# Two attention layers of a 12-layer kernel: group loops written out, output projection of each half phase moved among the score rows of the next

## What was changed

All four compute engines' group loops become Python loops, so each group's instructions are written out and their waits compare with constants; the load queue keeps its loop. The output projection leaves the end of its half phase: TensorE does tile t of it ahead of score row t (t = 0 to 3) of the next half phase, and VectorE adds that tile to x just ahead of the maximum of the same row. After the last half phase of a layer it is done by itself. The high and low parts of the output weights are made during the first half phase's score steps instead of at the phase's start, and the turning of the last token tile comes ahead of score row 1 instead of after it.

```diff
         def chunks_after(self, u, q):
             early = EARLY.get(self.m.kind, 1)
-            return [self.m.ch + u - 1] if self.qt and q == 0 and 1 <= u <= early else []
+            if q or not 1 <= u <= early:
+                return []
+            return [(self.m.ch if self.qt else self.m.ch - early) + u - 1]
 ...
-                with pool.Fori(0, m.groups) as g:
+                for g in range(m.groups):
 ...
-                with act.Fori(0, m.groups) as g:
+                for g in range(m.groups):
 ...  (VectorE)
+                        elif ph.units:
+                            dve.wait_ge(ph.sem("o_lo"), ph.units)
 ...
-                    maximum(0, 0)
-                    maximum(0, 1)
-                    turned(HT - 1)
-                    for row in range(1, AHEAD[qt]):
-                        if row > 1:
-                            maximum(row // HT, row % HT)
+                    for row in range(AHEAD[qt]):
+                        if before and row < HT:
+                            add(before, row)
+                        if row == 1:
+                            turned(HT - 1)
+                        maximum(row // HT, row % HT)
                         if row and c.kind == ATT3:
                             inverse(row - 1)
 ...
-                with dve.Fori(0, m.groups) as g:
-                    dve.wait_ge(sem("x_ready"), g * TT + c.xb)
-                    phase(g, 0)
-                    phase(g, 1)
+                before = None
+                for g in range(m.groups):
+                    for qt in range(2):
+                        phase(g, qt, before)
+                        before = Phase(c, g, qt)
+                for t in range(HT):
+                    add(before, t)
 ...  (TensorE)
+                def out_project(ph, t):
+                    first = 2 if c.kind == ATT3 else 1
+                    if t == 0:
+                        pe.wait_ge(ph.sem("o_lo"), ph.units + m.heads if c.kind == ATT3 else ph.no + 1)
+                        if ph.qt == 0:
+                            for i in range(first, m.ch):
+                                ready_(ph, i)
+                    if t >= 2:
+                        pe.wait_ge(sem("x_ready"), ph.x + (t - 1))
+                    n = m.heads if c.kind == ATT3 else 1
+                    for h in range(n):
+                        w = part_(ph, first + h // 3, (h % 3) * D, (h % 3 + 1) * D)
+                        ins = mm3(Y[:, 2 + t % 2, :], m.o_hi[...], m.o_lo[...], *w, h == 0, h == n - 1)
+                    ins.then_inc(ph.sem("wo"), 1)
 ...
-                    for row in range(2):
-                        pe.wait_ge(ph.sem("k_out"), ph.tiles + row + 1)
-                        ...
-                        scores(0, row)
-                    turned(HT - 1)
+                    for row in range(AHEAD[qt]):
+                        if before and row < HT:
+                            out_project(before, row)
+                        if row == 1:
+                            turned(HT - 1)
+                        seen = min(row + 1, HT)
+                        pe.wait_ge(ph.sem("k_out"), ph.tiles + seen)
+                        ...
+                        scores(row // HT, row % HT)
 ...
-                    if qt == 0:
-                        project(Phase(c, g, 1), 0)
-                    elif not last:
-                        begin(Phase(c, g, 0, later=1))
-                    pe.wait_ge(ph.sem("o_lo"), ph.units + m.heads if c.kind == ATT3 else ph.no + 1)
-                    ...
-                    for t in range(HT):
-                        ...  (the four tiles, as in out_project)
+                    if after and after.qt:
+                        project(after, 0)
+                    elif after:
+                        begin(after)
 
                 begin(Phase(c, 0, 0))
-                with pe.Fori(0, m.groups - 1) as g:
-                    phase(g, 0)
-                    phase(g, 1)
-                phase(m.groups - 1, 0)
-                phase(m.groups - 1, 1, last=True)
+                phases = [Phase(c, g, qt) for g in range(m.groups) for qt in range(2)]
+                for before, ph, after in zip([None] + phases, phases, phases[1:] + [None]):
+                    phase(ph.g, ph.qt, before, after)
+                for t in range(HT):
+                    out_project(phases[-1], t)
+                out_projected(phases[-1])
```

More of the change, by code:

```diff
@@ L628, in lo @@
                         split_lo(ph.chunk + i, (c.cb + i) % 2, w_hi=m.w_hi, w_lo=m.w_lo, to=ph.w_slot(i))
-                    if qt == 0 and c.kind == ATT1:
-                        lo(1)
                     if c.kind == ATT3:
@@ L638, in phase @@
                                 .then_inc(ph.sem("rot"), 1)
-                        if qt == 0:
-                            lo(2)
-                            lo(3)
                     else:
@@ L907, in out_hi @@
                         nc.scalar.activation(m.o_hi[:, u, :], m.o_raw, ACT.Copy).then_inc(ph.sem("o_hi"), 1)
-                    if qt == 0 and c.kind == ATT1:
-                        hi(1)
                     proj, turned = (project1, turned1) if c.kind == ATT1 else (project3, turned3)
@@ L915, in phase @@
                         turned(t)
-                        if c.kind == ATT3 and qt == 0 and t < 2:
-                            hi(2 + t)
                     exponent(0, 0)
@@ L1276, in attention, with phase @@
                     dve.wait_ge(sem("aux"), c.aux)
-                def phase(g, qt):
+                def phase(g, qt, before):
                     ph = Phase(c, g, qt)
@@ L1412, in phase, with add @@
                     out_lo(m.heads - 1)
-                    for t in range(HT):
-                        dve.wait_ge(ph.sem("wo"), ph.no * HT + (t + 1))
-                        xs = x[:, qt * HT + t, :]
-                        nc.vector.tensor_tensor(xs, Y[:, 2 + t % 2, :], xs, ALU.add).then_inc(sem("x_ready"), 1)
-                with dve.Fori(0, m.groups) as g:
-                    dve.wait_ge(sem("x_ready"), g * TT + c.xb)
-                    phase(g, 0)
-                    phase(g, 1)
+                def add(ph, t):
+                    if t == 0:
+                        dve.wait_ge(sem("x_ready"), max(c.xb, ph.x - HT))
+                    dve.wait_ge(ph.sem("wo"), ph.no * HT + (t + 1))
+                    xs = x[:, ph.qt * HT + t, :]
+                    nc.vector.tensor_tensor(xs, Y[:, 2 + t % 2, :], xs, ALU.add).then_inc(sem("x_ready"), 1)
+                before = None
[5 more added lines that the diff above has]
+                    add(before, t)
                 xc[0] += TT * m.groups
@@ L1785, in begin, with free, out_projected, phase @@
                     project(ph, 0)
-                def phase(g, qt, last=False):
+                def free(count):
+                    for _ in range(count):
+                        for part in "ab":
+                            pe.sem_inc(sem(f"w_free_{part}"), 1)
+                def out_project(ph, t):
+                    first = 2 if c.kind == ATT3 else 1
+                    if t == 0:
+                        pe.wait_ge(ph.sem("o_lo"), ph.units + m.heads if c.kind == ATT3 else ph.no + 1)
[7 more added lines that the diff above has]
+                        w = part_(ph, first + h // 3, (h % 3) * D, (h % 3 + 1) * D)
+                        ins = mm3(Y[:, 2 + t % 2, :], m.o_hi[:, h, t * P:(t + 1) * P], m.o_lo[:, h, t * P:(t + 1) * P], *w, h == 0, h == n - 1)
+                    ins.then_inc(ph.sem("wo"), 1)
+                def out_projected(ph):
+                    if ph.qt:
+                        pe.wait_ge(ph.sem("wo"), ph.no * HT + HT)
+                        free(m.ch - (2 if c.kind == ATT3 else 1))
+                def phase(g, qt, before, after):
                     ph = Phase(c, g, qt)
[L1790 to L1794, removed]
                     def turned(t):
@@ L1881, in phase @@
                         turned(t)
-                    for row in range(2):
-                        pe.wait_ge(ph.sem("k_out"), ph.tiles + row + 1)
+                    for row in range(AHEAD[qt]):
[5 more added lines that the diff above has]
+                        pe.wait_ge(ph.sem("k_out"), ph.tiles + seen)
                         if c.kind == ATT1:
-                            pe.wait_ge(ph.sem("q_out"), ph.tiles + row + 1)
+                            pe.wait_ge(ph.sem("q_out"), ph.tiles + seen)
                         pe.wait_ge(ph.sem("v_lo"), ph.tiles + HT - 1 + ph.row_bank(row) // 2)
-                        scores(0, row)
-                    turned(HT - 1)
-                    pe.wait_ge(ph.sem("proj"), ph.tiles + HT)
+                        scores(row // HT, row % HT)
+                    if before:
+                        out_projected(before)
                     if qt:
+                        pe.wait_ge(ph.sem("proj"), ph.tiles + HT)
                         free(2 if c.kind == ATT3 else 1)
```

(20 more changed lines are left out.)

## The computation

```python
x = x + _L1_attn_ref(_layernorm(x), Wq, bq, Wk, bk, Wv, bv, Wo, bo)
...
x = x + _L3_attn_ref(_layernorm(x), Wq, Wk, Wv, Wo)

def _L3_attn_ref(x, Wq, Wk, Wv, Wo):
    q, k, v = heads(x @ Wq.T), heads(x @ Wk.T), heads(x @ Wv.T)
    q = q * cos + _rotate_half(q) * sin
    k = k * cos + _rotate_half(k) * sin
    scores = jnp.einsum('bkgtd,bksd->bkgts', q, k) / math.sqrt(128)
    attn = softmax(where(causal, scores, -inf))
    out = jnp.einsum('bkgts,bksd->bkgtd', attn, v)
    return out @ Wo.T
# _L1_attn_ref: the same without rotation, with biases on q, k, v and the output
```

## Where the time went without the edit

| | |
|---|---|
| three runs | 3508.3, 3509.88, 3517.13 us |
| span of the profiled execution | 3516.9 us (the run of 3517.13 us is the one beside it) |
| TensorE (PE) busy | 3066.8 us, 87% of the span |
| VectorE (DVE), ScalarE (ACT), GpSimd (POOL) busy | 1968.2, 1434.8, 949.9 us |
| TensorE granted clock, whole span | 0.920 of full speed |
| A1, 840 to 1612 us | TensorE busy 714.41 of 772 us, granted clock 0.90 |
| A3, 2166 to 3416 us | TensorE busy 1111.41 of 1250 us, granted clock 0.96 |

### Profiler output for the unedited kernel

The page is one execution under the profiler, slowest core; times in us unless marked ns, Lnnn a source line. Parts: engine busy times, 40 slices in busy tenths (PEclk is TensorE's granted clock), DMA queues, the critical chain, the costliest instruction groups (busy, mean ns, idle before and its releaser), DMA issues. The chain is left out here.

```text
span 3516.9 us, 44922 instructions
## 1 busy us (share of the span) xinstructions
PE 3066.8 (87%) x15312; PEld 2484.3 (71%) x15312; DVE 1968.2 (56%) x3459; ACT 1434.8 (41%) x2968; POOL 949.9 (27%) x750
## 2 busy tenths in 40 slices
PE   7999999997989999998666667989888898989877
PEld 6787778776766767677455456777777777777765
DVE  3544334456666667576445536656556566656562
ACT  3333333333555656463223223434344444434341
POOL 4454445443111111113022032313222322313222
PEclk9999999998998989889778688999999999999998
DMA  3222222221000000002111121000000001000001
GB/s 114 84 98 90 90 90 94 85 93 48 10 11 1 20 1 10 1 1 75 49 45 36 40 69 51 19 19 19 19 19 19 23 15 37 15 23 19 19 25 51
DMA packets 30149, 144.91 MB, mean 41 GB/s; under 512 B 4176, under 2 KB 4560, under 8 KB 29920
## 3 DMA queue, kind: packets, MB, share of 16 engines
q1 hardware_dynamic: 29920, 141.95, 12.1%
HBM read 139.85 MB, written 2.10 MB: 40 GB/s over the span
## 5 line engine op out<-in xcount | busy, mean ns | idle before, releaser
L547 POOL TENSOR_TENSOR w_lo<-raw,w_hi 128x1024 fp32r<-128x1024 f32 (+1 forms) x292 | 579.1, 1995 | 794.8 <-ACT w_hi L693 623.2
L1363 DVE TENSOR_TENSOR a_pt_lo<-Y,a_pt_hi 128x512 fp32r<-128x512 f32 (+3 forms) x768 | 422.9, 555 | 175.2 <-ACT a_pt_hi L895 168.9
L895 ACT ACTIVATE a_pt_hi<-Y 128x512 fp32r<-128x512 f32 (+3 forms) x768 | 373.9, 491 | 323.3 <-PE Y L1854 315.2
L1344 DVE TENSOR_REDUCE a_nmax<-W 128x1 f32<-128x128 f32 (+7 forms) x512 | 383.3, 753 | 112.2 <-PE W L1835 108.4
L887 ACT ACTIVATE a_prob<-W,a_nmax 128x128 f32<-128x128 f32 (+7 forms) x512 | 378.6, 739 | 116.5 <-DVE a_nmax L1344 112.3
L1854 PE MATMUL Y<-ident,a_prob 128*128 128x128 f32 x2304 | 404.0, 287 | 7.8 <-DVE a_prob L1355 7.3
L693 ACT ACTIVATE w_hi<-raw 128x1024 fp32r<-128x1024 f32 (+1 forms) x260 | 214.8, 843 | 323.5 <-PE Y L350 125.8
L348 PE MATMUL W<-w_hi,xt_hi 128*128 128x512 f32 (+1 forms) x704 | 258.6, 367 | 62.0 <-issue 43.7
L1854 PEld LDWEIGHTS Y<-ident,a_prob 128*128 128x128 f32 x2304 | 276.5, 146 | 40.4 <-DVE a_prob L1355 8.4
L637 POOL TENSOR_TENSOR a_rot<-a_rot,a_by_sin 128x640 f32<-128x640 f32 x64 | 100.1, 1564 | 713.7 <-DVE a_by_sin L1325 713.7
L348 PE MATMUL W<-xt_hi,w_hi 128*128 128x512 f32 (+1 forms) x672 | 267.5, 398 | 18.4 <-issue 7.5
(11 more groups left out here) (291 smaller groups left out, 7103.5 us busy)
## 6 DMA issues: line engine op xcount, KB each, us to landing
raw<-in_weights SPq DMA_DIRECT2D x170, 768.0 KB, 4.2
x<-in_x SPq DMA_DIRECT2D x2, 1024.0 KB, 7.2
out<-x SPq DMA_DIRECT2D x1, 2048.0 KB, 7.4
f_bias<-in_ffn_b SPq DMA_DIRECT2D x6, 256.0 KB
a_bias_qkv<-in_att_qkv_b SPq DMA_DIRECT2D x1, 768.0 KB
f_own_block<-in_own_block SPq DMA_DIRECT2D x2, 256.0 KB
a_bias_o<-in_att_o_b SPq DMA_DIRECT2D x1, 256.0 KB
a_cos<-in_rope_cos SPq DMA_DIRECT2D x1, 256.0 KB
```

What stands on the lines that cost most here:

```text
L547: nc.gpsimd.tensor_tensor(w_lo[to][:, lo:hi], raw[:, slot, lo:hi], w_hi[to][:, lo:hi].bitcast(F32), ALU.subtract).then_inc(sem(f"w_lo_{par ...
L895: nc.scalar.activation(m.pt_hi[s][:, ph.cols(j):HALF], Y[:, s, ph.cols(j):HALF], ACT.Copy).then_inc(ph.sem("pt_hi"), 1)
L1344: nc.vector.tensor_reduce(m.nmax[:, row % 8:row % 8 + 1], ph.scored(row, q), AX, ALU.max, negate=True).then_inc(ph.sem("nmax"), 1)
L1363: nc.vector.tensor_tensor(m.pt_lo[s][:, q], Y[:, s, q], m.pt_hi[s][:, q].bitcast(F32), ALU.subtract)\
```

## Expected

The prediction took TensorE to bound both attentions. Loop ends in A3 (42) and A1 (23), moved projection in A3 (50) and A1 (10), less 10 for VectorE, made 115 us, so 3395 us, between 3335 and 3460.

## On the chip

Change in run time: -3.8%.

The changed kernel takes 3378.99 us (median of four runs, 3362.64 to 3385.04) against 3513.51 us for the kernel before: ratio 0.9619, 95% interval 0.9587 to 0.9651, a gain of 134.5 us. The profiled execution (3377.67 us) spans 3375.9 us, 141.0 less than the one of before.

The account below looks back on a forecast made before the run.

Parts of the forecast that it names:

- TensorE bounds the attentions: Both attentions: TensorE's stream is nearly gapless within the heads and idles where a half phase begins; 115 us gain in all.
- The loop ends: TensorE's waits for its own instructions and the slow clock behind them go: 42 us in A3, 23 us in A1.
- The moved projection: Matmul blocks ahead of score rows 0 to 3 fill waits: A3 40 us plus 10 us clock, A1 10 us.
- The score rows' part: First score rows in A3: 40 of 60 us of waits for exponentials, turned keys, values and probabilities go.
- The clock's share: A3 matmuls gain from a higher clock: 15 us behind loop ends, 10 us with the moved projection.
- VectorE's lost pause: Rotation of tile 0 closely follows the last head's output, with only one further projection to hide it; costs 10 us.
- The strongest way to slower: Written-out instructions arrive late on TensorE, 7 us twice in each of 24 half phases: 336 us, about 3730 us; slower 0.05.

## Looking back

### Why the prediction was right in its time and wrong in its parts

The forecast was 3395 us, with 3335 to 3460 as range; 3379 us is inside. Its parts, one by one:

- *TensorE bounds the attentions and idles where half phases begin and groups end.* Right: TensorE executes the same matmuls after as before, and in the second attention (A3) its idle time fell by 53.4 us of 138.0 and its busy time by 36.4 us through a higher clock, together the 89.8 us by which this layer is shorter. By layer the sum was close too: 82 us forecast and 90 measured in A3, 33 and 44 in the first attention (A1). What it had wrong is which part of the change gives what.
- *The loop ends are worth 65 us, apart from the rest.* This step failed. With the four loops alone written out the kernel took 3479 us, 30 us less; with TensorE's alone 3461, 48 us less. In A3 that gave 36 to 38 us against 42 forecast (19 to 22 us of idle time and 13 to 18 us through the clock, for 27 and 15), so the reading of the stalls was right. In A1 it gave nothing with all loops written out, in place of 23 us: 16.6 us of stalls went, and the same matmuls took 21.6 us longer at a lower clock. And the gain is not apart from the rest: with the projection moved and the loops kept, the kernel took 3396 us and the stalls in A3 were 2.5 us, not 27.0. What the written-out loops add on top of the move is 17 us by the medians and 9 us between the two profiled executions; 4 us are stalls seen in the trace, and where the rest lies was not found. That the two overlap is seen in the stalls; by the times alone, 30 and 112 us against 134 for both, it would not be clear.
- *The moved projection is worth 60 us.* Undersized by almost half: by itself, with loops, it gave 112 us (ratio 0.9678). The score rows' part was well sized: A3's waits for turned keys, values and exponentials went from 53.1 to 15.5 us, 38 us, for 40 forecast. Missing in the sum was that the move also takes away most of the loop ends' cost. The clock's share was too small as well: A3's matmuls take 36.4 us less after, for 25 forecast with the loops' part included. And A1, put at 10 us, was 42 us shorter with the move alone: 25 us of idle time, of which 15 are stalls at loop ends (16.6 to 1.5 us), and 17 us at a higher clock.
- *VectorE's lost pause costs 10 us.* Not seen: in A3 TensorE waits for no rotation after. In its place TensorE waits 18.4 us more for the copy of a head's output out of PSUM. The conversion of the output weights now stands in ScalarE's order within the first heads, just ahead of that copy, as here (TensorE's wait of 2.08 us and ScalarE's two operations before it):

```profile
2131.12 1.56 ACT L847 ACTIVATE a_w_hi<-raw 128x1024 fp32r<-128x1024 f32 x2
...
2133.62 0.60 ACT L901 ACTIVATE a_by_sin<-Y 128x512 f32<-128x512 f32 x1
...
2134.36 0.48 PE L348 MATMUL Y<-a_pt_hi,a_v_hi 128*128 128x512 f32 x1 [2.08 <-ACT a_by_sin L901]
```

  Sixteen such waits, two in each group, are 2.1 to 3.1 us long; before, the two in the same places were about 1.0 to 1.3 and 1.6 us, and the other waits for this copy are about 0.5 us in both kernels. That the conversion causes the growth is read from this order, and no run took it away.
- *The strongest way to slower, written-out code that arrives late.* It did not come: after the change no wait of TensorE for its own instructions is left in either attention, and the packets on the two instruction queues fell from 229 to 169.

The main cause, then, is the moved projection: 112 of some 130 to 135 us are there without the loops being written out. (The move includes the later conversion of the output weights and the last tile's turning one score row earlier; no run has either alone, so their share of the 112 us isn't known.) It works in two ways. It gives TensorE 2.86 us of ready work ahead of each of the first four score rows; with the same four tiles in one piece ahead of the first row the kernel took 3426 us (3411 to 3454), 47 us more than tile by tile. And it takes the wait for its own last projection away from the loop's branch. That this wait is what made the loop end dear was tested on the kernel before: with only the next group's first projection put between the output projection and that wait, the branches in A3 kept their 3.4 to 3.7 us, the stalls behind them fell from 27.0 to 7.5 us, and the kernel took 3494 us instead of 3506. With the move and the loops the three long branches of A3 showed 0.6 to 1.1 us each, in place of about 4.5; two more branches there were short, 0.2 us, for a reason that is open.

The Trainium skill says in "Runtime: NRT & Kernel Launch", section "Instruction fetch mechanics", that a taken branch whose target lies outside the instruction window forces a fetch before execution goes on, and that this is one reason why kernels prefer unrolling. The traces agree that a taken branch can be long: those of the kernel before took 3.46 to 5.16 us, those that fall out of the loop 0.08. No view shows the fetch itself. The traces add that the engine need not stand still meanwhile.

The Trainium skill gives, in "Advanced Engine Details and Errata", section "Control Flow Timing", about 108 ns for compare-and-branch. In the kernel before only the branches that are not taken are near that, at 82 and 83 ns; the taken ones are not.

### What to carry to other kernels

Before writing a loop out, look at what the engine waits for just ahead of its branch: a wait for its own last result empties the queue and shows the whole branch, while a few microseconds of independent queued work behind that wait hide most of it (here 4.5 us became 0.6 to 1.3 us). A product that nobody needs soon is best kept as filler for the places where a chain through three other engines starts, in pieces as long as one turn of that chain rather than in one block. Two gains that come from the same idle time don't add: a sum should say, for each term, whether it would still be there once the others are taken.

### What was not expected of the hardware

In the first attention the clock can stay low although TensorE hardly pauses. This stretch of the kernel after has TensorE busy for 49.29 of 50 us at a mean granted clock of 0.62, so mostly at 1.2 of 2.4 GHz:

```profile
860.00:910.00 50.00, 49.29 (x189) 36.21 (x189) 23.52 (x49) 24.60 (x72) 10.25 (x26) 0.62 0.05 17
```

The kernel before has 0.93 in the same 50 us. How long that lasts differs from kernel to kernel: in the profiled executions A1's mean clock was 0.88 with the loops written out, 0.90 before, 0.92 after. Against the kernel before, the same matmuls of A1 took 21.6 us longer with the loops written out and 13.9 us less after the change, as much as the stalls at issue there; why the clock doesn't rise sooner is open.
